# Row statistics of batches 0 to 2, for both routed expert stages, taken in the attention stages ahead of them

**Profiler page.** One profiled execution on the slowest core, in us unless ns is written; L12 is line 12 of the kernel. 1 busy time (PEld: TensorE's weight loads), 2 busy tenths in 40 slices (PEclk: granted clock), 3 DMA queues, 4 the chain that ended last, 5 costly groups with the idle time before them and its releaser, 6 DMA issues. The chain is left out here.

```text
span 1843.7 us, 30370 instructions
## 1 busy us (share of the span) xinstructions
PE 1553.6 (84%) x10499; PEld 1028.7 (56%) x10502; DVE 1068.6 (58%) x2785; ACT 839.6 (46%) x1753; POOL 541.4 (29%) x587
## 2 busy tenths in 40 slices
PE   5999887772657768998999999999999936999994
PEld 2232376552235546774557456555746715888883
DVE  6444555567585463336884796488467465444443
ACT  2667523032631011333773776478378413555551
POOL 3200110071241143440182065027205314333321
PEclk8999996786878888998999999999999967999997
DMA  3000200361034224863042034013202124777875
GB/s 129 1 1 1 92 12 1 106 214 47 1 118 150 64 72 129 249 190 150 25 138 92 12 104 138 1 49 135 72 3 98 61 91 139 230 230 236 236 229 171
DMA packets 92639, 194.27 MB, mean 105 GB/s; under 512 B 10944, under 2 KB 54848, under 8 KB 92168
## 3 DMA queue, kind: packets, MB, share of 16 engines
q1 hardware_dynamic: 74984, 134.24, 22.6%
q0 software_dynamic: 17536, 58.51, 9.7%
HBM read 149.15 MB, written 49.64 MB: 108 GB/s over the span
## 5 line engine op out<-in xcount | busy, mean ns | idle before, releaser
L3578 ACT ACTIVATE l3x_prob<-l3x_biased,l3x_neg_max 128x512 f32<-128x512 f32 x256 | 184.2, 721 | 46.2 <-DVE l3x_neg_max L3709 42.0
L3709 DVE CUSTOM_DVE_ANT_0 l3x_biased<-ps,l3x_mask 128x512 f32<-128x512 f32 x256 | 174.4, 686 | 11.3 <-PE ps L3444 5.1
L3007 PE MATMUL ps<-l3f_x_hi,l3f_w 128*128 128x256 f16 x1012 | 171.2, 274 | 3.8 <-DVE l3f_x_lo L3134 2.4
L414 ACT ACTIVATE l0x_prob<-ps 128x1024 f32<-128x1024 f32 x128 | 122.5, 1027 | 72.9 <-PE ps L365 72.9
L3454 PE MATMUL ps<-ident,l3x_prob 128*128 128x128 f32 x1024 | 142.6, 283 | 1.4 <-ACT l3x_prob L3578 1.4
L3007 PE MATMUL ps<-l3f_x_lo,l3f_w 128*128 128x256 f16 x506 | 138.7, 274 | 0.0
L3123 DVE TENSOR_TENSOR l3f_h<-l3f_silu,ps 128x256 f32<-128x256 f32 x115 | 48.3, 421 | 140.5 <-ACT l3f_silu L3072 140.5
L3470 PE MATMUL ps<-l3x_probT,l3x_v 128*64 128x256 f32 x1024 | 124.6, 385 | 5.0 <-ACT l3x_probT L3587 5.0
L3454 PEld LDWEIGHTS ps<-ident,l3x_prob 128*128 128x128 f32 x1024 | 112.1, 143 | 23.2 <-issue 11.7
L3587 ACT ACTIVATE l3x_probT<-ps 128x512 f32<-128x512 f32 x192 | 112.2, 586 | 28.2 <-PE ps L3454 28.1
L3007 PEld LDWEIGHTS ps<-l3f_x_hi,l3f_w 128*128 128x128 f16 x1012 | 99.4, 98 | 18.7 <-issue 4.4
(11 more groups left out here) (631 smaller groups left out, 3603.6 us busy)
## 6 DMA issues: line engine op xcount, KB each, us to landing
l3f_w<-l3f_parts SPq DMA_DIRECT2D x23, 1408.0 KB, 6.6
l3f_w<-l3f_parts SPq DMA_DIRECT2D x23, 768.0 KB, 6.3
l3x_raw<-in_l3f_weights POOLq DMA_DIRECT2D x32, 544.0 KB, 4.1
l3f_parts<-l3x_raw_parts POOLq DMA_DIRECT2D x32, 544.0 KB, 3.2
l2f_w<-in_l2f_w SPq DMA_DIRECT2D x46, 256.0 KB, 3.3
xs_rows<-in_blank_rows SPq DMA_DIRECT2D x1, 5934.0 KB, 27.2
l2f_xs<-xs_rows SPq DMA_DIRECT2D x23, 258.0 KB, 3.4
l1x_raw_ring<-in_l3x_weights SPq DMA_DIRECT2D x10, 512.0 KB, 5.2
```

What stands on the lines that cost most here:

```text
L414: nc.scalar.activation(prob[:, n % KEPT, 2 * h:2 * h + 2, :], ps[:, bank:bank + 2, :], ACT.Sigmoid, scale=0.25).then_inc(prob_ready, 1)
L3007: last = nc.tensor.matmul(ps[:, f % RING, g * N:(g + 1) * N], w13[:, i, part, c * 2 * F + at:c * 2 * F + at + P], x[:, i, c, :], start=(n ...
L3578: nc.scalar.activation(prob[:, unit % 4, :], biased[:, unit % 4, :], ACT.Exp, scale=-1.0, bias=neg_max[:, u // 4, u % 4:u % 4 + 1], accum_ ...
L3709: V.tensor_tensor_reduce(out=biased[:, unit % 4, :], in0=ps[:, u % 3, :], in1=mask[:, u % 8 // 2, :], scale=-1.0, scalar=3.0e38, op0=ALU.a ...
```

**Starting point.**

| what | value |
|---|---|
| time, median of 3 runs | 1844.34 us |
| lowest and highest run | 1841.9 and 1848.35 us |
| time of the profiled execution | 1845.5 us |
| span of the profiled execution | 1843.7 us |
| mean granted clock of TensorE | 0.916 of full speed |
| TensorE busy (matmul) | 1553.6 us, 84% |
| VectorE busy | 1068.6 us, 58% |
| ScalarE busy | 839.6 us, 46% |
| GpSimd busy | 541.4 us, 29% |

**Reference program.**

```python
def _layernorm(x, axis=-1, eps=1e-05):
    m = jnp.mean(x, axis=axis, keepdims=True)
    v = jnp.var(x, axis=axis, keepdims=True)
    return (x - m) / jnp.sqrt(v + eps)
...
x = x + _L2_xattn_ref(_layernorm(x, axis=-1), ctx_1024, ctx_1024, ...)
x = x + _L2_ffn_ref(_layernorm(x, axis=-1), ...)     # routed, 8 experts
x = x + _L3_xattn_ref(_layernorm(x, axis=-1), ctx_1024, mask_BxSxS2_ff0, ...)
x = x + _L3_ffn_ref(_layernorm(x, axis=-1), ...)     # routed, 8 experts
```

**Patch.** The statistics of batches 0 to 2 of both routed stages are taken by VectorE in the stage ahead: in the autocorrelation stage after the addition of batch b (b = 0, 1, 2), in the parallel attention stage at three places in the attention of the last batch. They stay in a tile that lives through the whole kernel. GpSimd raises the 12 columns of variances to the power -1/2 in one instruction, at the end of its work in that stage. In the routed stage VectorE normalises batch 0 at once, takes the statistics of batch 3, and normalises batches 1, 2 and 3. In the parallel attention stage `inv` now shares the tile of `total`. The order of work of TensorE and ScalarE is the same as before.

```diff
@@ autocorrelation_stage @@
             bias_rows(B - 2)
             bias_rows(B - 1)
+            following.pool(pool, early_ready)
...
                     V.tensor_tensor(own, own, ps[:, out_bank(b, i), :].rearrange("p (j d) -> p j d", j=2), ALU.add
                                     ).then_inc(rows_added, 1)
+                if b + 1 < B:
+                    dve.wait_ge(rows_added, 2 * b + 2)
+                    following.take(dve, norms[0].bn, b, early_order, early_ready)
+
+
+class RowStatistics:
+
+
+    EARLY = B - 1
+
+    def __init__(self, core, ctx):
+        self.core, self.nc = core, core.nc
+
+        def sb(tile, cols):
+            return ctx.enter_context(core.nc.sbuf_tensor(f"early_{tile}", [P, self.EARLY * TT, *cols], F32))
+
+        self.mv = sb("mv", [2])
+
+    def take(self, dve, bn, b, order, ready):
+        V, t = self.nc.vector, slice(b * TT, (b + 1) * TT)
+        for j in range(TT):
+            last = V.bn_stats(bn[:, j, :], self.core.x[:, b * TT + j, :])
+        last.then_inc(order, 1)
+        dve.wait_ge(order, 2 * b + 1)
+        for j in range(TT):
+            last = V.bn_aggr(self.mv[:, b * TT + j, :], bn[:, j, :])
+        last.then_inc(order, 1)
+        dve.wait_ge(order, 2 * b + 2)
+        V.tensor_scalar(self.mv[:, t, 1], self.mv[:, t, 1], 1e-5, None, ALU.add).then_inc(ready, 1)
+
+    def pool(self, pool, ready):
+        pool.wait_ge(ready, self.EARLY)
+        var = self.mv[:, :, 1]
+        self.nc.gpsimd.tensor_tensor(var, var, self.core.neg_half[:, 0:self.EARLY * TT], ALU.pow)
+
+    def apply(self, b, dst, done):
+        for j in range(TT):
+            t = b * TT + j
+            last = self.nc.vector.tensor_scalar(dst(j), self.core.x[:, t, :], self.mv[:, t, 0:1], self.mv[:, t, 1:2],
+                                                ALU.subtract, ALU.mult)
+        last.then_inc(done, 1)
...
@@ Router @@
-    def __init__(self, st, name):
-
-        self.st, self.nc, self.core, self.w_name = st, st.nc, st.core, name
-        self.norms = [Norm(st, f"_{b}") for b in range(B)]
+    def __init__(self, st, name, early):
+
+        self.st, self.nc, self.core, self.w_name, self.early = st, st.nc, st.core, name, early
+        self.norm = Norm(st, "_last")
...
-        for b in range(B):
-            self.norms[b].pool(pool, 0)
+        self.norm.pool(pool, 0)
...
-        parts = [self.norms[b].parts(dve, 0, lambda j, b=b: self.core.x[:, b * TT + j, :],
-                                     lambda j, b=b: self.kept_rows[:, b * TT + j, :], self.rows_normed) for b in range(B)]
-        parts[0][0]()
-        for b in range(B):
-            if b + 1 < B:
-                parts[b + 1][0]()
-            parts[b][1]()
+        last = (B - 1) * TT
+        statistics, apply = self.norm.parts(dve, 0, lambda j: self.core.x[:, last + j, :],
+                                            lambda j: self.kept_rows[:, last + j, :], self.rows_normed)
+        for b in range(B - 1):
+            self.early.apply(b, lambda j, b=b: self.kept_rows[:, b * TT + j, :], self.rows_normed)
+            if b == 0:
+                statistics()
+        apply()
...
@@ parallel_attention_stage @@
-        inv = st.sb("inv", [P, GROUPS, 4])
+        inv = total
...
             split.finish(pool)
+            following.pool(pool, early_ready)
...
+            def next_statistics(b):
+                dve.wait_ge(rows_added, (b + 1) * TT)
+                following.take(dve, norm.bn, b, early_order, early_ready)
+
+            def attention(b, pieces):
                 for u in range(UNITS + LAG_R - 3):
                     unit = b * UNITS + u
-                    if u % 4 == 3 and u > 8 and following:
-                        following.pop(0)()
+                    if u % 4 == 3 and u > 8 and pieces:
+                        pieces.pop(0)()
...
-                attention(b, norms(b + 1) if b + 1 < B else [])
+                attention(b, norms(b + 1) if b + 1 < B else [lambda n=n: next_statistics(n) for n in range(B - 1)])
```

More of the change, by code:

```diff
@@ L1764, in _, with autocorrelation_stage @@
             scaled_row(G * 2 - 1)
-def autocorrelation_stage(core, keys):
+def autocorrelation_stage(core, keys, following):
     nc, dram, ps = core.nc, core.dram, core.ps
@@ L1809, in autocorrelation_stage @@
         out_full, rows_added, cleared = st.sem("out_full"), st.sem("rows_added"), st.sem("rows_cleared")
+        early_order, early_ready = st.sem("early_order"), st.sem("early_ready")
         block = st.block()
@@ L2436, in vector_collect, with relu_experts_stage @@
             dve.wait_ge(self.added, c + 1)
-def relu_experts_stage(core, entry):
+def relu_experts_stage(core, entry, early):
     nc, dram = core.nc, core.dram
@@ L2449, in relu_experts_stage @@
     with Stage(core, "l2f") as st:
-        router = Router(st, "l2f_router")
+        router = Router(st, "l2f_router", early)
         slots = Slots(st, router, scaled=False)
@@ L2867, in vector_places, with gated_experts_stage @@
                         ).then_inc(self.weights_known, 1)
-def gated_experts_stage(core, out):
+def gated_experts_stage(core, out, early):
     nc, dram = core.nc, core.dram
@@ L2886, in gated_experts_stage @@
     with Stage(core, "l3f") as st:
-        router = Router(st, "l3f_router")
+        router = Router(st, "l3f_router", early)
         places = Places(st, router)
@@ L3223, in sync, with parallel_attention_stage @@
         sp.dma_start(self.wq[:], dram["l3x_parts"][:, :, 0:self.WQ]).then_inc(rest_in, 16)
-def parallel_attention_stage(core, entry):
+def parallel_attention_stage(core, entry, following):
     nc, dram, ps = core.nc, core.dram, core.ps
@@ L3692, in scale @@
                                 ).then_inc(scaled, 1)
-            def attention(b, following):
+            def next_statistics(b):
+                dve.wait_ge(rows_added, (b + 1) * TT)
+                following.take(dve, norm.bn, b, early_order, early_ready)
+            def attention(b, pieces):
                 for u in range(UNITS + LAG_R - 3):
                     unit = b * UNITS + u
-                    if u % 4 == 3 and u > 8 and following:
-                        following.pop(0)()
+                    if u % 4 == 3 and u > 8 and pieces:
+                        pieces.pop(0)()
                     if u < UNITS:
@@ L3738, in build @@
         core = Core(nc, ctx, dram)
+        early_rows = RowStatistics(core, ctx)
         with ExitStack() as kept:
@@ L3747, in build @@
             quantised_ffn_stage(core)
-            autocorrelation_stage(core, keys)
+            autocorrelation_stage(core, keys, early_rows)
         with ExitStack() as kept:
             entry = Entry(core, kept)
-            relu_experts_stage(core, entry)
-            parallel_attention_stage(core, entry)
-        gated_experts_stage(core, out)
+            relu_experts_stage(core, entry, early_rows)
+            parallel_attention_stage(core, entry, early_rows)
+        gated_experts_stage(core, out, early_rows)
 def lay_out(inputs):
```

**Effect.** Run time went down by 0.63%.

| | before | after |
|---|---|---|
| time, median of 6 runs | 1845.78 us | 1833.09 us |
| lowest and highest run | 1841.9 and 1849.88 us | 1831.73 and 1836.05 us |
| profiled execution: time, span | 1845.5, 1843.7 us | 1832.8, 1831.0 us |
| mean granted clock of TensorE | 0.916 | 0.920 |
| VectorE, GpSimd busy | 1068.6, 541.4 us | 1064.5, 540.2 us |

The ratio after to before is 0.9937, with a 95% interval of 0.9917 to 0.9957: 7.9 to 15.3 us faster. The medians are 12.7 us apart, and so are the two profiled spans.

What follows compares the result with a forecast made beforehand. VectorE was taken to set the pace at the start of each routed expert stage. The terms 4.4 + 4.4 - 0.8 = 8.0 us took 1844.3 us to 1836.0 us, 8 times in 10 between 1830.0 and 1841.5 us.

Steps and rivals of the forecast that it cites:

- The turn of batch 1: Head of each routed expert stage: TensorE's turn starts 4.9 us behind VectorE's first instruction, 4.4 us earlier than before.
- The routing behind: Softmax, ranks and experts' numbers in each routed stage: serial, so they should hand both 4.4 us gains on whole.
- A higher clock: TensorE ahead of a routed stage's first turn: less idling could give another 1 to 2 us a stage, counted in range only.
- The additions: Three statistics blocks in each attention stage: the autocorrelation gap of 2.83 us holds one; the last attention batch pays about 0.8 us.
- The rival: Attention stages: VectorE lacks slack, six blocks cost 12.8 us against 8.8 us won, about 1848 us; slower given 0.04.
- The sum: Whole kernel: 4.4 us from each routed stage less 0.8 us for added blocks, 8.0 us faster.
- The heads' part: Starts of the two routed expert stages: 4.4 us won in each, 8.8 us together.

**Why the prediction was right, and where its sum fell short.**

**The main cause.** The change makes the kernel faster because VectorE's statistics leave the heads of the two routed expert stages, where everything waited for them. Between a stage's first VectorE instruction and the start of its softmax, its head, lay 22.2 and 22.5 us before and 18.3 and 17.3 us after: 9.1 us of the 12.7 us by which the profiled spans differ. The two softmaxes of the kernel before, at whose starts its heads end:

```profile
647.09 0.29 DVE L2106 TENSOR_REDUCE l2f_top<-ps 128x16 f32<-128x128 f32 x1 [2.78 <-PE ps L2076]
...
1500.12 0.29 DVE L2106 TENSOR_REDUCE l3f_top<-ps 128x16 f32<-128x128 f32 x1 [7.83 <-PE ps L2076]
```

With only the first stage changed its head took 18.3 us and the second's 21.7 us; with only the second changed it was 22.1 and 17.7 us. Four unused statistics blocks put back into each head made the heads 16.9 us longer, 2.1 us a block, and TensorE's turn of batch 1 came 8.2 us later in each. A block starts 2.1 us behind the one before it on VectorE (624.90 and 627.03 us), so a block in this place is paid one for one.

**The turn of batch 1, 4.4 us earlier in each stage: right.** The prediction counted one normalisation, one statistics block and a second normalisation ahead of that turn, 4.9 us. It came out at 4.96 and 4.95 us, where 9.39 us stood before in both stages. Three blocks left the head, but that of batch 3 moved ahead of the turn, so the path lost two blocks and not three. The third gives nothing: behind that turn TensorE goes through to the last score without a wait for VectorE in both kernels.

**The routing behind hands the gain on: right, to within TensorE's clock.** From the softmax's start to the experts' numbers the first stage took 13.98 us before and 14.00 us after. Between the turn and the softmax the heads lost 0.5 us and won 0.7 us, so that they came out 3.9 and 5.1 us shorter in place of 4.4 each. That is the clock. Batch 1's turn always ran at a granted clock of 0.50, 1.2 GHz, and the change to 2.4 GHz fell somewhere in the scores behind it. The scores of batch 0, which follow it, took 2.95 and 3.25 us before, 3.46 and 2.53 us after. With nothing but additions elsewhere, or one stage changed, they took between 2.49 and 3.62 us. The Trainium skill, "TensorE: Matmul & The Clock Gate", section "What's actually happening", says that the moment of this change differs from run to run of one kernel, because the monitor isn't tied to the kernel's start. The trace agrees where the head is unchanged: in the second stage these scores took 3.25, 3.62 and 2.49 us in three profiles. In the first stage the loss may belong to the change all the same: the three profiles with the same change there have 3.46, 3.49 and 3.52 us, the three without it 2.88, 2.95 and 3.22 us.

**A higher clock from the shorter idle stretch ahead of the first turn, in the range only: nothing came of it.** The stretch fell from 7.50 to 3.27 us in the first stage and the first turn then ran at full clock, 1.09 us instead of 1.97 us. But the next turn waited for VectorE in any case, and ran at half clock as before.

**The additions, 0.8 us: too small to be told from nothing.** With all six blocks and both powers done but unused, the kernel took 1845.2 us against 1846.0 us before, a ratio of 1.0004 (0.9988 to 1.0019), which excludes neither 0 nor 0.8 us. TensorE's waits for VectorE in the last attention batch grew from 2.2 to 2.4 us at the scores' first matmuls, by 0.2 us and not 0.8. In the autocorrelation stage a block of 2.0 us filled a gap of 2.8 us while TensorE ran on.

**The rival, that VectorE has no slack where the blocks now stand and the time ends near 1848 us: out.** That needed 12.8 us from the additions; they cost at most 3.5 us by the interval.

**The sum, 8.0 us: the step that fell short.** The medians differ by 12.7 us, with an interval of 7.9 to 15.3 us, which 8.0 only just meets. The forecast time of 1836.0 us lies nearer to the measured 1833.09 us, by 2.9 us, than the gain does to its own, by luck: it started from the 1844.3 us of three runs, and six gave 1845.78 us. The heads' part was sized well, 8.8 us against 9.1. What the prediction left out of its sum is TensorE's clock and chance outside the heads, worth 3.6 us of the span between these two profiles. Of these, 2.5 us are there when the autocorrelation stage begins, ahead of all work that the change touches; that stage gave 0.2 us back, and 0.4 us lie between the heads and 0.9 us behind the second. In seven profiles that untouched beginning took from 534.7 to 540.6 us. Two places can be named. First, 1.9 us in the kernel's first 18 us, which the diff doesn't touch. VectorE normalises four tiles there beside GpSimd's casts. The kernel before:

```profile
11.77 1.03 POOL L286 CAST l0x_c_parts<-l0x_ctxT 128x1024 f16<-128x1024 f32 x1
...
11.82 5.88 DVE L133 TENSOR_SCALAR l0x_xn<-x_sb,l0x_mv,l0x_rstd 128x256 f32<-128x256 f32 x4 [0.94 <-POOL l0x_rstd L140]
...
12.88 2.13 POOL L288 TENSOR_TENSOR l0x_c_parts<-l0x_ctxT,l0x_c_parts 128x1024 f16<-128x1024 f32 x1
```

The changed kernel, from the timelines of the two engines:

```profile
12.43 1.07 POOL L286 CAST l0x_c_parts<-l0x_ctxT 128x1024 f16<-128x1024 f32 x1 [0.60 <-DMA l0x_ctxT<-in_ctxT]
```

```profile
11.87 3.99 DVE L133 TENSOR_SCALAR l0x_xn<-x_sb,l0x_mv,l0x_rstd 128x256 f32<-128x256 f32 x4 [0.94 <-POOL l0x_rstd L140]
```

A transfer landed later, GpSimd began 0.6 us later, and VectorE got through in 3.99 us. In all six other profiled executions, four of them with the early blocks of the first stage, it took 5.87 to 5.97 us. So this is chance of one execution and no part of the change. Second, 1 us at the opening of the last attention batch. TensorE idles 2.18 us there in both kernels. In the stretch that follows, before (columns: from:to us, length, busy us of PE, PEld, DVE, ACT and POOL, granted clock, DMA share, GB/s):

```profile
1360.00:1365.00 5.00, 4.57 (x21) 2.58 (x20) 3.59 (x11) 4.45 (x12) 0.00 (x0) 0.69 0.00 0
```

and after:

```profile
1354.00:1359.00 5.00, 4.57 (x28) 2.25 (x27) 4.28 (x13) 4.83 (x14) 0.00 (x0) 1.00 0.01 2
```

The clock fell after that idle stretch in one and not in the other. Elsewhere between the heads some of it was lost again.

**What stays open.** Whether all that lies beyond the heads is chance isn't settled. The kernel in which only the first routed stage used early statistics was 5.2 to 11.3 us faster by its interval, more than its head's 3.9 us. The changed kernel, with a tile of their own given back to the parallel attention stage's reciprocals, was 9.6 to 16.4 us faster, more than both heads' 8.9 us. The profiles point to no one place. Outside the heads the span was 1795.4 to 1796.1 us in the three profiles with a short first head and 1797.7 to 1799.0 us in the four others, but in the changed kernel this comes from the untouched beginning: between its heads it took 830.1 us, against 830.6 us before. In the two other kernels with a short first head that stretch took 825.8 and 826.5 us, in the three with a long one and some change 828.8 to 829.5 us.

TensorE's clock goes with the excess. Over 30 runs of the kernel before, time and mean granted clock moved together, from 1854.93 us at 0.911 to 1836.59 us at 0.923, about 1.1 us for 0.001 by a straight line through them all. The runs with the reciprocals' own tile had a mean clock of 0.9228, those of the kernel before beside them 0.9184. At that rate, an estimate, 4.9 of the 12.8 us between their means are the clock's, and 7.9 us are left, less than the heads' 8.9 us. For the first stage alone (0.9210 against 0.9187) 2.6 of 8.8 us are, and 6.2 us are left against its head's 3.9 us. Whether the shorter heads raised the clock or chance did, no run here shows. The shared tile of sums and reciprocals isn't the cause, and neither are the early blocks by themselves.

**What to carry to other kernels.**

After a barrier, list what the first engine does before TensorE's unbroken chain begins; only that part of its work is worth moving, and the sum of its instructions' times gave here, to a tenth of a us, how much earlier that chain began. Statistics of rows that are already final can go into the waits of the stage ahead, where an engine with gaps longer than the block took them here at no cost that could be measured. A gain of half a per cent has to be shown by the section it was made in: in seven profiled executions the last addition ahead of the first routed stage started anywhere from 620.8 to 626.5 us, behind code that no change touched but for blocks without effect.

**What the runs showed of the hardware.**

GpSimd's power took 1.02 to 1.06 us over 128 x 4 elements in the heads of the kernel before (1.30 us in those of the changed kernel) and 2.28 us over 128 x 12: one instruction for three batches was cheaper than three, but not free.

TensorE kept its full clock through an idle stretch of 3.27 us at the first routed stage's start, for the 1.09 us of its first turn, and had half of it at the next turn. It did so in all four profiles with this head. Stretches of the changed kernel:

```profile
624.00:625.20 1.20, 1.09 (x8) 0.86 (x8) 1.20 (x4) 0.47 (x1) 0.00 (x0) 1.00 0.39 72
627.50:629.50 2.00, 1.94 (x9) 1.64 (x10) 2.00 (x7) 0.60 (x1) 0.00 (x0) 0.50 0.80 218
...
1472.40:1474.40 2.00, 1.97 (x8) 1.57 (x8) 1.82 (x10) 0.60 (x1) 0.00 (x0) 0.50 0.22 47
```

In the second routed stage, after 3.15 us idle, the first turn had already half the clock and took 1.97 us; after 3.15 to 3.16 us idle in three other profiles it took 1.40, 1.77 and 1.88 us. In the kernel before, after 7.4 to 7.5 us idle, both had half. None of this moved the softmax, since the second turn waited for VectorE in any case.

GpSimd's instructions beside VectorE's normalisation cost more than the normalisation itself: four tiles that took 1.38 us elsewhere took 5.88 us beside GpSimd's casts at the kernel's start. The Trainium skill, "SBUF — State Buffer", section "SBUF: two separate sides", says that the two engines share a pair of ports, and that for some forms of VectorE's instructions whichever of the two begins first holds it for its whole instruction. The trace agrees: the slowest of the four tiles took 2.28 us in place of 0.4 us, beside GpSimd instructions of up to 2.13 us, and when GpSimd's stream began 0.6 us later, VectorE's four tiles took 1.9 us less.
